# An expert loop written out tile by tile, with one late group of attention adds

## Chip, cores and metric

The kernel runs on one core of one Trainium2 chip. The metric is the time of one execution on the device, in microseconds; runs are compared by their medians.

## What is computed

The reference takes 2048 token rows of 256 values and adds two branches to them, both fed by the layer-normed rows:

```python
xn = layernorm(x)
# linear attention, 16 heads, per batch of 1024 rows
q = k = elu(heads(xn @ Wqk + bqk));  v = heads(silu(xn @ Wv + bv));  u = silu(xn @ Wu + bu)
att = (u * layernorm(q @ (k.T @ v), ln_g, ln_b)) @ Wo + bo
# mixture of experts, 8 experts, the two best of each row, hidden width 512
ffn = sum over the two experts e of  gate_e * ((silu(xn @ w1[e].T) * (xn @ w3[e].T)) @ w2[e].T)
out = x + att + ffn
```

Every matrix product is made of three fp16 products (high x high, high x low, low x high), so values are kept as a high and a low half.

## The kernel before, in words

**First part (to 115 us).** Rows are normed, the router picks two experts for each row, and GpSimd (Pool) scatters the rows to an HBM buffer `slots`, sorted by expert and padded to whole tiles of 128 rows. There are ST = 39 tiles at most, and for each tile one expert. The attention's keys and values are summed meanwhile. `out` is filled with `x` by a DMA.

**The expert tiles (from 115 us).** For tile t:
- SyncE (SP) loads the tile transposed with `load_x` (a DMA transpose into one of four buffers `xg`).
- TensorE computes `hidden(t)`: 12 products of 512 columns each into the banks `ps_a` and `ps_b`. It reads the tile's expert number into a register first (`expert_of`).
- ScalarE takes silu of `ps_a`; VectorE multiplies (`h_mul`); ScalarE and VectorE make the high and low halves (`h_hi`, `h_lo`); SP turns them with a DMA transpose into `hT`.
- TensorE computes `down(t)`, two tiles later in its order: 12 products of 256 columns.
- ScalarE scales the rows by their gates, from the metadata that SP loads, and writes them to a row place `ysb` (`y_out`). There are four row places and four metadata places.
- Pool adds the row place to the rows of `out` with an indirect, accumulating DMA (`add_expert`, line 455). Each add waits for the add of two tiles earlier, and for all adds of earlier experts (`added_before`), since two tiles of different experts can hold the same token.

ScalarE writes a row place again only when its earlier add has landed, and SP loads metadata again only then too.

**The attention pairs.** For each of NP = 8 pairs of token tiles: TensorE's `q_kv` (12 products of 128 columns, bank `ps_c1`), VectorE's `center` (layer norm: statistics, a Newton inverse root of eleven tiny operations, scaling), halves on ScalarE and VectorE, TensorE's `turn` (8 transposing products, `ps_c0`), scaling by `y_norm`, the gate product `z_mul`, halves, TensorE's `project` (12 products of 256 columns, `ps_c1`), and `finish`, which leaves the result in SBUF over the pair's part of `uT`. Pool adds a pair to `out` with an accumulating DMA of 256 KB (`add_attention`, line 464).

**The order.** Each engine's program is one step of four tiles and one pair. Steps 0 and 1 are written out; steps 2 to 4 and 5 to 8 are two hardware loops; tiles 36 to 38 are written out behind them. In the loops the tile's number is a register, so addresses such as that of `kT` in `q_kv` are computed by register operations. Pool adds the first four pairs behind the first loop (after tile 19) and the other four behind the second (after tile 35), each time after all earlier expert adds have landed, and it starts the next expert add when the pairs have landed. `hold` is a wait followed by an increment of a semaphore that nothing reads.

Of the kernel before, what the change touches and what calls it, by code (L numbers as in the profile page):

```python
# [28 lines left out]
I32 = mybir.dt.int32  # L29
ALU = mybir.AluOpType  # L30
# [3 lines left out]
P = 128  # L34
# [30 lines left out]
NEWTON = 3  # L65
ROUTE_WORDS = 3 * TT * E + 2 * TOPK * TT * E + 6 * TT + TOPK * TT + E * TT + 5 * E + E * E \
# [4 lines left out]
def build(nc, x, wattn, wexp, params, bias_rows, out):  # L71
    ctx = ExitStack()
    with ctx:  # L73
# [85 lines left out]
        meta = [view(stage, 1024 + 4 * r, [2]) for r in range(4)]  # L159
# [3 lines left out]
        ysb = [view(stage, 4112 + 256 * r, [D]) for r in range(2)]  # L163
        hT = [view(stage, 4624 + 512 * r, [2 * IC, P], F16) for r in range(2)]
        ysb += [view(area, 3072 + 256 * r, [D]) for r in range(2)]
# [104 lines left out]
        def is_first(s):  # L270
            return isinstance(s, int) and s == 0

        def fin(p):
            return uT[:, bass.ds(p * KD * 2 * P, KD * 2 * P)]

        def hold(eng, semaphore, value):


            eng.wait_ge(semaphore, value)
            eng.sem_inc(held, 1)  # L280
# [9 lines left out]
        STEPS = [(2, NP // BATCHES + 1, 0), (NP // BATCHES + 1, NP + 1, 1)]  # L290
        TAIL = range(4 * (NP + 1), ST)
# [4 lines left out]
        def _(sp):  # L296
# [31 lines left out]
            def load_x(t, r, first=False):  # L328
                if not first:
                    hold(sp, b_done, t - 3)  # L330
                sp.dma_start_transpose(
                    xg[r], slots16[bass.ds(t, 1), :, 0:2 * D].rearrange("a p c -> (a p) c")
                ).then_inc(xg_loaded[r], 16)

            def slot_step(t, visit2, r, first=False, more=True):
                r2 = r % 2
                hold(sp, hl_ready, t + 1)
                if not (first and r < 2):
                    hold(sp, y_done, t - 1)
                sp.dma_start_transpose(hT[r2], h16[r2][:, :, :].rearrange("p h i -> p (h i)")  # L340
                                       ).then_inc(hT_done[r2], 16)
                if more:
                    load_x(t + 3, (r + 3) % 4, first and r == 0)
                if not first:
                    hold(sp, y_added[r2], 16 * visit2)
                sp.dma_start(meta[r], slot_tiles[:, bass.ds(t, 1), D:ROW].rearrange("p a c -> p (a c)")
                             ).then_inc(meta_loaded[r], 16)
            for r in range(3):
                load_x(r, r, True)
            transpose_k(3)  # L350
            for r in range(4):
                slot_step(r, r // 2, r, first=True)
            with sp.Fori(1, NP + 1) as s:
                for r in range(4):
                    slot_step(4 * s + r, 2 * s + r // 2, r)
            for t in TAIL:
                slot_step(t, t // 2, t % 4, more=t + 3 < ST)
# [5 lines left out]
        def _(pool):  # L363
# [82 lines left out]
            def added_first(t, i):  # L446
                return pool.value_load(added_before[0:1, i, bass.ds(t, 1)], min_val=16, max_val=16 * (ST + 1))  # L447

            def add_expert(t, visit2, r):

                hold(pool, y_ready, t + 1)
                for i in range(2):
                    hold(pool, y_added[i], added_first(t, i))
                hold(pool, y_added[r % 2], 16 * (1 + visit2))
                g.indirect_dma_start(out, bass.IndirectOffsetOnAxis(ap=meta[r][:, 0:1].bitcast(I32), axis=0),  # L455
                                     ysb[r], None, compute_op=ALU.add).then_inc(y_added[r % 2], 16)
# [10 lines left out]

            def step(s):
                for r in range(4):
                    add_expert(4 * s + r, 2 * s + r // 2, r)  # L470
            pool.wait_ge(slot_ready, 3)
            step(0)
            step(1)
            for i, (lo, hi, b) in enumerate(STEPS):
                with pool.Fori(lo, hi) as s:
                    step(s)
                add_attention(i * NP // 2, (i + 1) * NP // 2, 4 * hi)
            for t in TAIL:
                add_expert(t, t // 2, t % 4)

        @block.scalar
        def _(act):
# [127 lines left out]
            def silu(t, r2):  # L610
                act.wait_ge(a_done, t + 1)
                wait(act, h_ready, t - 1)
                a.activation(s32[r2], ps_a[r2][:], ACT.Silu, scale=1.0 / SCALE).then_inc(s_ready, 1)  # L613

            def h_hi(t, r2, visit2):
                act.wait_ge(h_ready, t + 1)
                wait(act, hT_done[r2], 16 * visit2)
                a.activation(h16[r2][:, 0, :], h32[r2], ACT.Copy).then_inc(hh_ready, 1)  # L618

            def y_out(t, r, r2, visit):  # L620
                act.wait_ge(y_done, t + 1)
                act.wait_ge(meta_loaded[r], 16 * (visit + 1))
                if not (isinstance(visit, int) and visit == 0):
                    act.wait_ge(y_added[r2], 16 * (2 * visit + r // 2))
                a.activation(ysb[r], ps_y[r2][:, 0:D], ACT.Copy, scale=meta[r][:, 1:2]  # L625
                             ).then_inc(y_ready, 1)

            def u_gates(p):

                pair = uT[:, bass.ds(p * KD * 2 * P, KD * 2 * P)]  # L630
                if is_first(p):
                    act.wait_ge(uT_ready, KD * NP)
                a.activation(pair, pair, ACT.Silu).then_inc(gates_ready, 1)

            def n_hi(p):
                act.wait_ge(n_ready, 2 * (p + 1))
                if is_first(p):
# [15 lines left out]

            def step(s, b):
                t = 4 * s
                p = None if is_first(s) else s - 1
                silu(t, 0)
                h_hi(t, 0, 2 * s)
                if p is not None:
                    u_gates(p)  # L660
                    y_out(t - 2, 2, 0, s - 1)
                silu(t + 1, 1)
                if p is not None:
                    n_hi(p)
                h_hi(t + 1, 1, 2 * s)
                if p is not None:
                    y_out(t - 1, 3, 1, s - 1)
                silu(t + 2, 0)
                h_hi(t + 2, 0, 2 * s + 1)
                y_out(t, 0, 0, s)  # L670
                if p is not None:
                    y_norm(p)
                    z_hi(p)
                silu(t + 3, 1)
                h_hi(t + 3, 1, 2 * s + 1)
                y_out(t + 1, 1, 1, s)
            act.wait_ge(w_lo, E - 1)
            step(0, 0)
            step(1, 0)
            for lo, hi, b in STEPS:  # L680
                with act.Fori(lo, hi) as s:
                    step(s, b)
            for t in TAIL:
                silu(t, t % 2)
                h_hi(t, t % 2, t // 2)
                y_out(t - 2, (t - 2) % 4, t % 2, (t - 2) // 4)
            for t in range(ST - 2, ST):
                y_out(t, t % 4, t % 2, t // 4)

        @block.vector  # L690
        def _(dve):
# [264 lines left out]
            def h_mul(t, r2):  # L956
# [3 lines left out]
                v.scalar_tensor_tensor(h32[r2], ps_b[r2][:], 1.0 / SCALE, s32[r2],  # L960
                                       ALU.mult, ALU.mult).then_inc(h_ready, 1)

            def h_lo(t, r2):
                dve.wait_ge(hh_ready, t + 1)
                v.tensor_tensor(h16[r2][:, 1, :], h32[r2], h16[r2][:, 0, :], ALU.subtract  # L965
                                ).then_inc(hl_ready, 1)

            def center(p):

                dve.wait_ge(o_done, p + 1)  # L970
                if is_first(p):
# [3 lines left out]
                for j in range(2):  # L975
                    hold(dve, c_stats, 2 * p + j + 1)
# [3 lines left out]
                      newton[:, 1, 0:2], EPS, c_rstd, p)  # L980
                for j in range(2):
# [8 lines left out]
            def z_mul(p):  # L990
                dve.wait_ge(yT_ready, 2 * (p + 1))
                dve.wait_ge(gates_ready, p + 1)
                v.tensor_tensor(z32, yT[:, :, :].rearrange("p c t -> p (c t)"),
                                uT[:, bass.ds(p * KD * 2 * P, KD * 2 * P)], ALU.mult).then_inc(z_ready, 1)
# [5 lines left out]
            def finish(p):  # L1000
                dve.wait_ge(f_done, p + 1)
                v.scalar_tensor_tensor(fin(p).rearrange("p (j d) -> p j d", d=D),
                                       ps_c1[:, :].rearrange("p (j d) -> p j d", d=D), 1.0 / SCALE,
                                       o_bias[:].unsqueeze(1).broadcast_to([P, 2, D]),
                                       ALU.mult, ALU.add).then_inc(fin_ready, 1)

            def step(s, b):
                t = 4 * s
                p = None if is_first(s) else s - 1
                h_mul(t, 0)  # L1010
                h_lo(t, 0)
                if p is not None:
                    center(p)
                h_mul(t + 1, 1)
                h_lo(t + 1, 1)
                if p is not None:
                    n_lo(p)
                h_mul(t + 2, 0)
                h_lo(t + 2, 0)
                if p is not None:  # L1020
                    z_mul(p)
                    z_lo(p)
                h_mul(t + 3, 1)
# [267 lines left out]
```

## Time and profile before

| | |
|---|---|
| runs | 328.94, 332.66, 335.66 us (median 332.66) |
| profiled execution | 330.59 us, span 328.7 us |
| mean granted TensorE clock | 0.907 |
| busy, share of the span | TensorE 74%, VectorE 56%, ScalarE 47%, Pool 46% |
| DMA | 48.98 MB, mean 149 GB/s |

The profile is of one execution; its times are counted from the first instruction. A row of the timeline has the start, the duration, the engine and line, the tiles written and read, and in brackets how long the engine had been idle and what ended that. Matmuls are pipelined: the distance of two starts is their price, and the duration of a row holds the pipeline's end too. The rows on which the prediction rests stand below.

### The profile page before, as it was taken

The numbers are of one execution on the slowest core, as the hardware profiler recorded it, in microseconds if no ns is written. First come the engines' busy times: TensorE is split into PE (matmuls) and PEld (weight loads), VectorE is DVE, ScalarE is ACT, GpSimd is POOL, SyncE is SP. The second block draws the span as 40 slices with busy tenths as digits, with TensorE's granted clock in tenths as the row PEclk, the third lists the DMA queues.
The fourth block names the chain that finished last, engine by engine and source line by source line (L and its number), as shares of the span: only waits on it lengthen the run. The fifth ranks groups of instructions, "written<-read, shape, count | busy, mean of one in ns | idle before, by whom it ended". The sixth has DMA issues, their size and how long they took to land. (4 is left out here: it accounts for less than half of the span.)

```text
span 328.7 us, 6702 instructions
## 1 busy us (share of the span) xinstructions
PE 242.3 (74%) x1656; PEld 150.2 (46%) x1657; DVE 182.8 (56%) x433; ACT 154.2 (47%) x288; POOL 149.8 (46%) x129
## 2 busy tenths in 40 slices
PE   0239996899340098999999999999678999997100
PEld 0127554365240034666566656666335566664100
DVE  4897999869830013565747656575714765633000
ACT  2968858969460023454454536454324453633000
POOL 5382388888877300333233333236053424243631
PEclk9999899599955569999999999999997999999955
DMA  7999934268923246869786876769948868688922
GB/s 214 381 429 428 418 133 100 83 165 290 213 99 113 80 96 117 119 106 128 109 131 97 125 114 97 125 101 123 170 57 123 124 112 127 93 134 95 128 34 32
DMA packets 89991, 48.98 MB, mean 149 GB/s; under 512 B 78098, under 2 KB 87314, under 8 KB 88788
## 3 DMA queue, kind: packets, MB, share of 16 engines
q1 hardware_dynamic: 80020, 33.36, 44.6%
q0 software_dynamic: 9952, 15.38, 25.8%
q8 instruction: 10, 0.16, 0.2%
q14 instruction: 9, 0.07, 0.1%
HBM read 18.01 MB, written 15.38 MB: 102 GB/s over the span
## 5 line engine op out<-in xcount | busy, mean ns | idle before, releaser
L1167 PE MATMUL bank<-regions 128*128 x468 | 109.8, 386 | 26.3 <-DMA regions<-slots 22.4
L1167 PEld LDWEIGHTS bank<-regions 128*128 128x128 f16 x468 | 44.6, 99 | 78.4 <-issue 32.8
L455 POOL DMA_INDIRECT out<-regions x20 | 32.4, 1620 | 75.0 <-issue 57.3
L1180 PE MATMUL bank<-regions 128*128 x468 | 58.8, 276 | 8.4 <-DMA regions<-regions 8.4
L1180 PEld LDWEIGHTS bank<-regions 128*128 128x128 f16 x468 | 45.9, 99 | 23.3 <-issue 10.4
L960 DVE SCALAR_TENSOR_TENSOR regions<-bank,regions 128x512 f32<-128x512 f32 x39 | 26.8, 686 | 53.5 <-PE bank L1167 53.5
L455 POOL DMA_INDIRECT out<-area,regions x19 | 29.5, 1553 | 58.9 <-issue 43.9
L426 POOL DMA_INDIRECT slots<-xrow,slot x32 | 42.4, 1326 | 12.8 <-issue 9.4
L613 ACT ACTIVATE regions<-bank 128x512 f32<-128x512 f32 x39 | 23.1, 592 | 50.5 <-PE bank L1167 49.5
L618 ACT ACTIVATE regions<-regions 128x512 f16<-128x512 f32 x39 | 24.6, 630 | 40.5 <-DVE regions L960 40.5
L965 DVE TENSOR_TENSOR regions<-regions 128x512 f16<-128x512 f32 x39 | 27.2, 696 | 28.3 <-ACT regions L618 28.3
L1088 PE MATMUL bank<-wa,xT 128*128 128x512 f16 x96 | 26.4, 417 | 0.0
L766 DVE SCALAR_TENSOR_TENSOR regions<-regions 128x3072 f16<-128x3072 f32 x7 | 23.5, 3353 | 0.0
L523 ACT ACTIVATE regions<-regions 128x3072 f16<-128x3072 f32 x8 | 22.2, 2775 | 2.2 <-issue 1.1
L1051 PE MATMUL bank<-ident,xrow 128*128 128x128 f16 x64 | 9.3, 298 | 16.5 <-POOL xrow L410 15.8
L1120 PE MATMUL bank<-area 128*128 128x128 f32 x64 | 11.9, 333 | 7.1 <-ACT area L557 6.6
L1120 PEld LDWEIGHTS bank<-area 128*128 128x128 f32 x64 | 11.2, 242 | 10.0 <-ACT area L557 8.6
L426 POOL DMA_INDIRECT slots<-padrow,padslot x7 | 14.0, 1998 | 2.1 <-issue 2.1
L1088 PEld LDWEIGHTS bank<-wa,xT 128*128 128x128 f16 x96 | 8.6, 103 | 12.9 <-issue 6.4
L625 ACT ACTIVATE regions<-bank,regions 128x256 f32<-128x256 f32 x20 | 9.3, 464 | 9.1 <-DMA regions<-slots 6.2
L1051 PEld LDWEIGHTS bank<-ident,xrow 128*128 128x128 f16 x64 | 5.4, 127 | 17.8 <-issue 10.0
L640 ACT ACTIVATE area<-area 128x512 f16<-128x512 f32 x8 | 5.0, 630 | 17.3 <-DVE area L982 17.3
(146 smaller groups left out, 316.3 us busy)
## 6 DMA issues: line engine op xcount, KB each, us to landing
regions<-wexp SPq DMA_DIRECT2D x8, 1536.0 KB, 21.3
out<-xT POOLq DMA_DIRECT2D x8, 256.0 KB, 6.6
area<-x SPq DMA_DIRECT2D x2, 768.0 KB, 7.9
regions<-wattn SPq DMA_DIRECT2D x1, 1032.0 KB, 10.7
out<-padrow POOLq DMA_DIRECT2D x1, 896.0 KB
regions<-slots SPq DMA_TRANSPOSE x39, 2.9
regions<-regions SPq DMA_TRANSPOSE x39, 3.4
regions<-slots SPq DMA_DIRECT2D x39, 1.0 KB, 2.2
```

Of the source, the lines that this page charges most:

```text
L426: return g.indirect_dma_start(slots, bass.IndirectOffsetOnAxis(ap=index, axis=0), row, None)
L455: g.indirect_dma_start(out, bass.IndirectOffsetOnAxis(ap=meta[r][:, 0:1].bitcast(I32), axis=0), ysb[r], None, compute_op=ALU.add).then_inc ...
L523: a.activation(w16[:, e, 0, :], raw(e), ACT.Copy, scale=SCALE).then_inc(w_hi, 1)
L613: a.activation(s32[r2], ps_a[r2][:], ACT.Silu, scale=1.0 / SCALE).then_inc(s_ready, 1)
L618: a.activation(h16[r2][:, 0, :], h32[r2], ACT.Copy).then_inc(hh_ready, 1)
L766: v.scalar_tensor_tensor(w16[:, e, 1, :], regions[:, (e + 2) * WCOLS:(e + 3) * WCOLS], SCALE, w16[:, e, 0, :], ALU.mult, ALU.subtract).the ...
L960: v.scalar_tensor_tensor(h32[r2], ps_b[r2][:], 1.0 / SCALE, s32[r2], ALU.mult, ALU.mult).then_inc(h_ready, 1)
L965: v.tensor_tensor(h16[r2][:, 1, :], h32[r2], h16[r2][:, 0, :], ALU.subtract).then_inc(hl_ready, 1)
L1088: last = mm(ps_qv[r][:], xT[:, t, KD * d + k, :], wa16[:, w, k * AC + WQ:k * AC + WQ + 2 * D], start=False, stop=(k == KD - 1 and n == 2))
L1120: last = mm(ps_kv[c][:, 0:P], kv32[r][:, c * P:(c + 1) * P], kv32[r][:, D + c * P:D + (c + 1) * P], start=start, stop=stop, skip_group_che ...
L1167: last = mm(bank_[:], xg[r][:, KD * d + k, :], w16[:, bass.ds(e, 1), w, at:at + I].rearrange("p a c -> p (a c)"), start=(k == 0 and n == 0 ...
L1180: last = mm(ps_y[r2][:, 0:D], hT[r2][:, IC * d + c, :], w16[:, bass.ds(e, 1), w, at:at + D].rearrange("p a c -> p (a c)"), start=(c == 0 a ...
```

## The change

The loops go: every engine's program is written out tile by tile, with the numbers of tiles and pairs as constants. A pair now begins with every third tile (2, 5, ..., 23), and its parts are spread over four tiles by `phase`: `q_kv` and `center` with tile t, `turn` and `z_mul` with t + 2, `project` and `finish` with t + 3. `q_kv` and `turn` go ahead of their tile's `hidden`. `project` writes `ps_c0` and no longer `ps_c1`, so `turn` waits for `finish` of the pair before, and `q_kv` for its scaled rows. All eight pairs are added to `out` in one group, behind the add of tile 26 and ahead of that of tile 27. There are eight row places, which lie in `xrow` (free by then), and 39 metadata places, so metadata loads wait for nothing. The increments of `held` go, except for two in each add.

```diff
+RING = 8
+PAIR_AT = [2 + 3 * p for p in range(NP)]
+FIN_AFTER = {PAIR_AT[NP - 1] + 4: (0, NP)}
...
+        ysb = [view(xrow_words, 256 * r, [D]) for r in range(RING)]
+        meta = view(xrow_words, 256 * RING, [ST, 2])
...
+        def phase(t, back):
+            return PAIR_AT.index(t - back) if t - back in PAIR_AT else None
...
+            for t in range(ST):                      # SP
+                turn_h(t)
+                if t + 3 < ST:
+                    load_x(t + 3)
+                load_meta(t)
...
+            def add_expert(t):                       # Pool
+                pool.wait_ge(y_ready, t + 1)
+                for i in range(2):
+                    pool.wait_ge(y_added[i], added_first(t, i))
+                    pool.sem_inc(held, 1)
+                pool.wait_ge(y_added[t % 2], 16 * (1 + t // 2))
+                g.indirect_dma_start(out, bass.IndirectOffsetOnAxis(ap=meta[:, t, 0:1].bitcast(I32), axis=0),
+                                     ysb[t % RING], None, compute_op=ALU.add).then_inc(y_added[t % 2], 16)
...
+            for t in range(ST):
+                if t in FIN_AFTER:
+                    add_attention(*FIN_AFTER[t], t)
+                add_expert(t)
...
+                if t >= RING:                        # ScalarE, y_out
+                    act.wait_ge(y_added[t % 2], 16 * (2 + (t - RING) // 2))
...
+            for t in range(ST + 2):                  # ScalarE
+                if phase(t, 2) is not None:
+                    y_norm(phase(t, 2))
+                if t < ST:
+                    silu(t)
+                if phase(t, 1) is not None:
+                    u_gates(phase(t, 1))
+                if phase(t, 2) is not None:
+                    z_hi(phase(t, 2))
+                if t < ST:
+                    h_hi(t)
+                if phase(t, 0) is not None:
+                    n_hi(phase(t, 0))
+                if t >= 2:
+                    y_out(t - 2)
...
+            for t in range(ST):                      # VectorE
+                if phase(t, 0) is not None:
+                    center(phase(t, 0))
+                if phase(t, 2) is not None:
+                    z_mul(phase(t, 2))
+                h_mul(t)
+                if phase(t, 0) is not None:
+                    n_rows(phase(t, 0))
+                h_lo(t)
+                if phase(t, 0) is not None:
+                    n_lo(phase(t, 0))
+                if phase(t, 2) is not None:
+                    z_lo(phase(t, 2))
+                if phase(t, 3) is not None:
+                    finish(phase(t, 3))
...
+            for t in range(ST + 2):                  # TensorE
+                if phase(t, 0) is not None:
+                    q_kv(phase(t, 0))
+                if phase(t, 2) is not None:
+                    turn(phase(t, 2))
+                if t < ST:
+                    hidden(t)
+                if phase(t, 3) is not None:
+                    project(phase(t, 3))
+                if t >= 2:
+                    down(t - 2)
```

## Rows read from the trace of the kernel before

**Rows 1.** Chain that ended last: start us, us, what.
```profile
306.67 7.21 DMA out<-xT
```

**Rows 2.** Timeline, Pool, tiles 35 to 38 and the second group.
```profile
300.00 1.55 POOL L455 DMA_INDIRECT out<-area,regions  x1 [2.31 <-DMA out<-area,regions]
304.44 4.96 POOL L464 DMA_DIRECT2D out<-xT  x4 [2.90 <-issue]
316.38 1.66 POOL L455 DMA_INDIRECT out<-regions  x1 [6.97 <-issue]
318.66 1.57 POOL L455 DMA_INDIRECT out<-regions  x1 [0.62 <-issue]
321.07 1.56 POOL L455 DMA_INDIRECT out<-area,regions  x1 [0.85 <-DMA out<-regions]
```

**Rows 3.** Timeline, Pool, first group; tiles 20, 22, 23, 25, 27 and 28.
```profile
225.00 4.95 POOL L464 DMA_DIRECT2D out<-xT  x4 [3.13 <-issue]
239.52 1.66 POOL L455 DMA_INDIRECT out<-regions  x1 [9.56 <-issue]
...
244.24 1.55 POOL L455 DMA_INDIRECT out<-area,regions  x1 [0.87 <-DMA out<-regions]
251.31 1.58 POOL L455 DMA_INDIRECT out<-area,regions  x1 [5.52 <-issue]
...
257.05 1.55 POOL L455 DMA_INDIRECT out<-regions  x1 [1.64 <-ACT area L625]
...
265.10 1.55 POOL L455 DMA_INDIRECT out<-area,regions  x1 [4.24 <-issue]
270.29 1.71 POOL L455 DMA_INDIRECT out<-regions  x1 [3.64 <-ACT regions L625]
```

**Rows 4.** Timeline, TensorE, first group: hidden(24), hidden(27), down(25).
```profile
225.38 2.76 PE L1167 MATMUL bank<-regions 128*128 x12
...
241.32 2.75 PE L1167 MATMUL bank<-regions 128*128 x12
247.57 2.74 PE L1180 MATMUL bank<-regions 128*128 x12 [3.50 <-DMA regions<-regions]
```

**Rows 5.** Waits, whole span: engine and line, for what: us, times, longest.
```profile
PE bank L1167 <- issue: 3.6, 7, 1.2
```

**Rows 6.** Timeline, TensorE: q_kv of pairs 0 and 1; tiles 37, 38, last down.
```profile
136.56 0.83 PE L1191 MATMUL bank<-kv,kT 128*128 128x128 f16 x12
...
154.58 1.02 PE L1191 MATMUL bank<-kv,kT 128*128 128x128 f16 x12
...
292.77 2.75 PE L1167 MATMUL bank<-regions 128*128 x12
...
296.67 2.75 PE L1167 MATMUL bank<-regions 128*128 x12
299.26 1.47 PE L1180 MATMUL bank<-regions 128*128 x12
...
306.39 1.48 PE L1180 MATMUL bank<-regions 128*128 x12 [3.22 <-DMA regions<-regions]
```

**Rows 7.** Timeline, TensorE, first tiles: down(0) and hidden(3).
```profile
126.61 1.48 PE L1180 MATMUL bank<-regions 128*128 x12 [0.83 <-DMA regions<-regions]
128.75 2.76 PE L1167 MATMUL bank<-regions 128*128 x12 [0.65 <-issue]
```

**Rows 8.** Timeline, ScalarE: y_out of tile 35.
```profile
296.87 0.47 ACT L625 ACTIVATE area<-bank,regions 128x256 f32<-128x256 f32 x1
```

**Rows 9.** DMA queues, 225 to 237, then 304 to 314; last, landings of L464.
```profile
q0 software_dynamic: 1088, 1.05, 66.4%
q1 hardware_dynamic: 3633, 0.82, 47.2%
...
q0 software_dynamic: 1088, 1.05, 79.5%
...
DMA to landing us min/median/max: 4.4/6.6/9.6
```

More of the change, by code:

```diff
@@ L268, in wait @@
                 eng.wait_ge(semaphore, value)
-        def is_first(s):
-            return isinstance(s, int) and s == 0
         def fin(p):
[L274 to L280, printed above, removed]
+            return uT[:, p * KD * 2 * P:(p + 1) * KD * 2 * P]
         x_tiles = x.rearrange("(t p) d -> p t d", p=P)
@@ L326, in _, with load_x, load_meta, turn_h @@
             sp.wait_ge(w_lo, E - 2)
[L328 to L349, printed above, removed]
-            transpose_k(3)
[L351 to L357, printed above, removed]
+            def load_x(t):
+                wait(sp, b_done, t - 3)
+                sp.dma_start_transpose(xg[t % 4], slots16[t, :, 0:2 * D]).then_inc(xg_loaded[t % 4], 16)
+            def load_meta(t):
+                sp.dma_start(meta[:, t, :], slot_tiles[:, t, D:ROW]).then_inc(meta_loaded[t % 4], 16)
+            def turn_h(t):
+                sp.wait_ge(hl_ready, t + 1)
+                wait(sp, y_done, t - 1)
+                sp.dma_start_transpose(hT[t % 2], h16[t % 2][:, :, :].rearrange("p h i -> p (h i)")
+                                       ).then_inc(hT_done[t % 2], 16)
+            for t in range(3):
+                load_x(t)
+            transpose_k(3)
+            for t in range(ST):
[3 more added lines that the diff above has]
+                load_meta(t)
             for i in range(2):
@@ L953, in _, with h_mul @@
             kv_lo(1)
-            def h_mul(t, r2):
+            def h_mul(t):
                 dve.wait_ge(b_done, t + 1)
@@ L975, in center @@
                 for j in range(2):
[L976 removed]
+                    dve.wait_ge(c_stats, 2 * p + j + 1)
                     v.bn_aggr(mv2[:, j, :], stats2[:, j, :]).then_inc(c_mv, 1)
@@ L980, in center, with n_rows @@
                       newton[:, 1, 0:2], EPS, c_rstd, p)
+            def n_rows(p):
+                wait(dve, nl_ready, p)
                 for j in range(2):
@@ L1155, in expert_of, with hidden @@
             def expert_of(t):
-                return pe.value_load(tile_expert[0:1, bass.ds(t, 1)], min_val=0, max_val=E - 1)
-            def hidden(t, r, r2, visit):
+                return pe.value_load(tile_expert[0:1, t:t + 1], min_val=0, max_val=E - 1)
+            def hidden(t):
                 e = expert_of(t)
-                pe.wait_ge(xg_loaded[r], 16 * (visit + 1))
-                for bank_, col, done, taken in ((ps_a[r2], W1, a_done, s_ready), (ps_b[r2], W3, b_done, h_ready)):
+                pe.wait_ge(xg_loaded[t % 4], 16 * (t // 4 + 1))
+                for bank_, col, done, taken in ((ps_a[t % 2], W1, a_done, s_ready), (ps_b[t % 2], W3, b_done, h_ready)):
                     wait(pe, taken, t - 1)
@@ L1183, in down, with q_kv @@
                 last.then_inc(y_done, 1)
-            def q_kv(p, b):
-                wait(pe, fin_ready, p)
+            def q_kv(p):
+                b = p // (NP // BATCHES)
+                if p == 0:
+                    pe.wait_ge(kT_done, 16 * (TT // CH))
+                    pe.wait_ge(kv_ready, BATCHES)
+                wait(pe, n_ready, 2 * p)
                 for j in range(2):
@@ L1199, in turn @@
                 pe.wait_ge(nl_ready, p + 1)
-                wait(pe, yT_ready, 2 * p)
+                wait(pe, fin_ready, p)
                 for c in range(KD):
@@ L1246, in _ @@
             pe.wait_ge(uT_ready, 2 * NP)
-            step(0, 0)
-            step(1, 0)
-            for lo, hi, b in STEPS:
-                with pe.Fori(lo, hi) as s:
-                    step(s, b)
-            for t in TAIL:
-                hidden(t, t % 4, t % 2, t // 4)
-                down(t - 2, t % 2, (t - 2) // 2)
-            for t in range(ST - 2, ST):
-                down(t, t % 2, t // 2)
+            for t in range(ST + 2):
[9 more added lines that the diff above has]
+                    down(t - 2)
 def kernel(**inputs):
```

161 lines of the change are left out of this document (27 added, 134 removed).

## Prediction

> **What bounds the kernel now.** I read the chain that ended last first, then the Pool rows at the end of the span, then TensorE's rows, then the DMA queues.
>
> The chain holds no matmul. It runs from an expert add over the second attention group (7.21 us of transfer behind the last two issues) to the last expert adds [rows 1]. TensorE's last matmul ends at 306.39 + 1.48 = 307.87 [rows 6]; the span is 328.7 us. So 20.8 us at the end belong to Pool: the second group starts at 304.44, its last transfer lands at 306.67 + 7.21 = 313.88, the next add starts 2.5 us later at 316.38, and three adds go out by 321.07 [rows 1, 2]. From there to the end of the span 7.6 us pass.
>
> The same group costs a second time in the middle. It starts at 225.00 and the next add at 239.52 [rows 3]. With four row places, ScalarE may not write tile 24's rows until tile 20's are added, and SyncE holds its transposes behind the same count; TensorE's down product of tile 25 starts only at 247.57 after 3.5 us of idling [rows 4]. A smaller loss is spread over the loop: TensorE idles 3.6 us in seven pieces ahead of a hidden product for "issue" alone [rows 5], mostly behind the q product, whose operand address the loop computes in registers.
>
> **The change, part by part.** The sum follows Pool's path, in the span of the profiled execution.
>
> *TensorE up to tile 28.* A plain tile costs 296.67 - 292.77 = 3.90 us, its hidden product 299.26 - 296.67 = 2.59. Four tiles and one pair take 154.58 - 136.56 = 18.02, so a pair costs 2.42 [rows 6]. The pair's products are the same eight sets as before, only closer together. The first q product goes ahead of tile 2's hidden product and lies in the 0.83 us for which TensorE waits on the first transpose [rows 7]; if that cover is gone it costs its own 0.83 at most. Tile 3 starts at 128.75 as now [rows 7]; tile 28 at 128.75 + 25 x 3.90 + 8 x 2.42 - 0.8 = 244.8. I take nothing for the loop gaps, since the operand addresses are now constants: the one written-out pair of before (the step that begins at 136.56) shows none, the rows with gaps are in the loops. Its other bound is the 3.6 us of [rows 5], which would push everything behind by as much. Down of tile 25, which starts at 247.57 now [rows 4], would start behind hidden(27) at 244.8 - 3.90 + 2.59 = 243.5, with all pairs done and not six of them. What is won here is won for Pool too, because the group waits for tile 26.
>
> The pair's longest wait, the centring on VectorE (statistics and a chain of eleven tiny operations), stands ahead of the tile's own h_mul now and behind TensorE's q product. It runs beside the 2.59 us hidden product, so h_mul, and with it that tile's transpose, comes later, by an estimate of a microsecond; down of that tile follows two tiles (7.8 us) later, which covers it. I cost it at nothing. The metadata loads no longer wait for the adds, so on SyncE's queue the transposes behind them wait for less.
>
> *The group's start.* Down of tile 26 starts at 244.8 + 2.59 and takes 1.48; y_out takes 0.47 [rows 8]: 249.3. From the end of a y_out (296.87 + 0.47) to its add at 300.00 are 2.66, from that add to the group 4.44 [rows 2, 8]. So the add of tile 26 starts at 252.0 and the group at **256.5**. All eight pairs are finished by tile 26.
>
> *The group's length.* Before shows four pairs, not eight. The first transfer lands 4.4 us after its issue at the best [rows 9]. Four took 313.88 - 304.44 = 9.4 us with nothing beside them, 1.68 for each further pair; and 239.52 - 2.5 - 225.00 = 12.0 us beside the transposes, 2.53 for each further pair. Eight give 16.2 or 22.1 us. The new group lies beside tiles 31 to 36, whose transposes go on, so it is nearest to the first group: **22.1**, landing at 278.6, next add at 281.1.
>
> *The twelve adds behind it.* This is what comes late next. During the group TensorE goes on, and the eight places let it: y_out of tile 35 needs tile 27's add landed, at some 285, and it is due then. But Pool then has tiles 27 to 38 to add. An add waits for the add of two tiles earlier: 321.07 - 316.38 = 4.7 for two in a quiet machine, 257.05 - 251.31 = 5.7 in a busy one [rows 2, 3]. A tile that begins a new expert waits for all adds of the experts before: 270.29 - 265.10 = 5.2, or 251.31 - 244.24 = 7.1 when a backlog is being added [rows 3]. By the reference's routing of these inputs (493, 530, 498, 573, 514, 515, 497, 476 rows) tiles 28 and 32 are such. So 27 to 28: 5.2; to 29: 2.3 [rows 2]; to 31: 5.2; to 32: 5.2; to 34, 36 and 38: 3 x 5.0. Together **32.9** (31.5 with all rows quiet, 39.4 with all busy). The last add starts at 314.0.
>
> *The end.* 328.7 - 321.07 = 7.6 behind the last add, as now [rows 2]: a span of **321.6**, 7.1 less than before.
>
> *What TensorE does meanwhile.* Tile 38 would start at 283.8 and TensorE end 11.2 later, as now [rows 6], at 295.0. In the 12 us of the first group it took 241.32 - 225.38 = 15.9 us for three tiles and two parts of a pair, at most 12.9 by the prices above, so it lost 3.0 [rows 4]; in 22 us that is 5.6. Its last rows are ready at about 301, their add could start at 304, ten microseconds ahead of Pool's 314.0. So stalls of up to ten microseconds behind tile 28 cost nothing, and stalls ahead of tile 28 cost in full.
>
> So of 20.8 us at the end and 8 in the middle, the change gives back most to a backlog: one long group late in the kernel, with a serial chain of adds behind it.
>
> **The rivals.**
>
> *The group runs at its quiet speed* (0.20). For it: the software queue got 66.4% of the engines beside the transposes' 47.2%, not so far from its 79.5% alone [rows 9]. Against: the first group took 12.0, not 9.4. With quiet adds too: 256.5 + 16.2 + 2.5 + 31.5 + 7.6 = 314.3.
>
> *Pool keeps up and TensorE sets the end* (0.04): 295.0 + 5.6 for TensorE, 0.5 for y_out, 2.66 and 7.6: 311.4. Group and adds would have to take 44.8 together, less than the 47.7 of the quiet rows.
>
> *The transposes keep half of the engines for as long as the group lasts, and the adds behind it stay at their busy prices* (0.16, the slower side). Four pairs alone used 79.5% of 10 us, so 7.95 us of all engines, eight 15.9. Both queues together had 113.6% beside each other [rows 9]; half of that makes the group 28.0 us. The Trainium skill says the like of the mechanism: its page "DMA: Bandwidth & Descriptors", section "Queues, rings and completion order", has each DMA engine go round between the queues that have work, a packet at a time. By that rule the half holds whenever both have work; the trace agrees only in part, 66.4 against 47.2. Then 256.5 + 28.0 + 2.5 + 39.4 + 7.6 = 334.0. It decides from the point where group and adds exceed 328.7 - 256.5 - 2.5 - 7.6 = 62.1 us; my sum has 55.0, this one 67.4. For it: the new group is twice as long, and the tiles beside it hold no pair, so a transpose pair comes every 3.9 us.
>
> *The written-out code doesn't run without gaps* (0.05): the 3.6 us of [rows 5] or more stay ahead of tile 28, 325.2 and up.
>
> **How the numbers follow.** The profiled execution has 330.59 us for its span of 328.7, so 1.9 lie around it; 321.6 gives 323.5, a ratio of 0.9785. Against the median of the three runs, 332.66, that is 325.5. On the same scale the quiet group is at 318, TensorE's bound at 315, half engines at 338, the gaps at 329. A measurement of this kernel tells some 2% from no change (its three runs span 2%), and the forecast is at 2.15%, close to that. The forecast has 0.55; about a third of that is beyond 2%, as most of what I costed at nothing can only add. Faster: 0.18 + 0.20 + 0.04 = 0.42. Slower by over 2% (above 339): 0.07 from the half engines, 0.03 from the rest, 0.10. The range leaves out the lower edge of the quiet group with TensorE's bound, and the upper half of the slower rival: 317 to 336.
>
> **What would show it.** Tile 28's hidden product near 245 and no idling of TensorE behind a q product; one group of eight Pool transfers starting near 256 and the next add near 281; row places never full for long; twelve adds in some 33 us, with Pool busy or waiting on its own landings to the end, and TensorE done some 13 us before the last add. The chain that ended last should again hold no matmul. I am wrong if TensorE idles ahead of tile 28 (the denser pairs then wait somewhere), if the group takes under 17 or over 26 us, or if adds behind the group go out faster than 2.3 us apart.

## Result and the profile after

The changed kernel takes 319.15 us (median of four runs, 317.68 to 320.35) beside 331.09 for the kernel before (four runs, 328.94 to 335.66): a ratio of 0.964, interval 0.956 to 0.972. Run again later, it gave 317.92 (median of five) and 0.965 (0.958 to 0.971). So it is faster by some 3.6%. The time lies inside the range, but the forecast was 2.15%, and the likeliest of its three readings was a change within 2%; that reading was wrong. Two traced executions further down, of the changed kernel run again and of the kernel with fewer passes, were disturbed and went into no ratio and no comparison of traces.

In the traces of one execution each, 330.59 us became 320.33, the span 328.7 became 318.5. Pool's timeline after, from the add of tile 26 to the last (start us, us, engine, line, operation, and in brackets the idle time ahead of it and what ended that). L441 is the expert add, L450 the attention add; the rows answer to [rows 2, 3]:

```profile
249.55 1.56 POOL L441 DMA_INDIRECT out<-xrow  x1 [2.20 <-DMA out<-xrow]
253.96 9.89 POOL L450 DMA_DIRECT2D out<-xT  x8 [2.85 <-DMA out<-xrow]
277.74 1.66 POOL L441 DMA_INDIRECT out<-xrow  x1 [13.88 <-issue]
283.48 1.90 POOL L441 DMA_INDIRECT out<-xrow  x1 [4.09 <-DMA out<-xrow]
285.69 1.57 POOL L441 DMA_INDIRECT out<-xrow  x1 [0.30 <-issue]
...
291.83 1.55 POOL L441 DMA_INDIRECT out<-xrow  x1 [0.83 <-DMA out<-xrow]
297.38 1.56 POOL L441 DMA_INDIRECT out<-xrow  x1 [4.00 <-DMA out<-xrow]
...
310.88 1.56 POOL L441 DMA_INDIRECT out<-xrow  x1 [0.48 <-DMA out<-xrow]
```

There is one group, at 253.96; the next add comes 23.8 us later; twelve adds follow in 33.1; behind the last one 7.6 us pass, as before. Two of the gaps (4.09 and 4.00) stand ahead of tiles 28 and 32, which begin a new expert.

TensorE's timeline after: L1114 is the hidden product (tiles 3, 28, 34, 38), L1127 the down product (tiles 31 and 38). The rows answer to [rows 4, 6, 7]:

```profile
126.30 2.76 PE L1114 MATMUL bank<-regions 128*128 x12 [0.68 <-issue]
242.65 2.75 PE L1114 MATMUL bank<-regions 128*128 x12
...
275.00 2.74 PE L1127 MATMUL bank<-regions 128*128 x12 [5.77 <-DMA regions<-regions]
277.54 4.29 PE L1114 MATMUL bank<-regions 128*128 x12
...
295.20 2.75 PE L1114 MATMUL bank<-regions 128*128 x12
...
303.39 1.69 PE L1127 MATMUL bank<-regions 128*128 x12 [2.47 <-DMA regions<-regions]
```

Up to tile 28 there is no stall: 242.65 - 126.30 = 116.35, forecast 116.05. Ten tiles without a pair take 39.0; from tile 28 to tile 38 pass 52.55. So TensorE loses 13.5 us beside and behind the group. The 5.77 us ahead of 275.00 are one late transpose. After that idling the granted clock (0.50 in the view below) is at the lower of its two levels, 1.2 GHz, until 280.6, and the hidden product at 277.54 takes 4.29 us in place of 2.75. The view by stretches, from 273.8 to 280.6 (length, busy us of TensorE, of its weight loads, VectorE, ScalarE, Pool, with the number of instructions; granted clock, DMA share, GB/s):

```profile
273.80:280.60 6.80, 5.59 (x20) 2.92 (x21) 0.69 (x1) 1.36 (x3) 1.66 (x1) 0.50 0.90 101
```

The chain that ended last isn't what I forecast. Before, it held no matmul [rows 1]; after, its shares by engine (page) and two of its longest pieces (start us, us, what; 239 to 318) are:

```profile
PE 50%; POOL 18%; DMA 12%; DVE 9%; issue 6%; POOLq 2%; SPq 1%; ACT 0%; DVEq 0%
```

```profile
260.66 14.20 DMA regions<-regions
...
300.95 0.48 ACT xrow L603
```

It runs through TensorE and through a transpose that took 14.2 us to land, and passes to Pool's sequencer where ScalarE's y_out of tile 37 ends (301.43). By this reading TensorE's stalls set the end. The rows say otherwise. At 301.4 Pool is at the add of tile 34, not of tile 37; these are the y_out of tiles 34 and 38, and the add of tile 34:

```profile
291.42 0.47 ACT L603 ACTIVATE xrow<-bank,xrow 128x256 f32<-128x256 f32 x1 [0.41 <-DMA xrow<-slots]
...
305.12 0.47 ACT L603 ACTIVATE xrow<-bank,xrow 128x256 f32<-128x256 f32 x1 [3.70 <-PE bank L1127]
```

```profile
301.81 1.56 POOL L441 DMA_INDIRECT out<-xrow  x1 [0.30 <-issue]
```

Tile 34's rows are ready at 291.89 and added 9.9 us later; the last rows are ready at 305.6 (305.12 + 0.47), and their add starts only at 310.88, behind the landings of the adds ahead of it. None of the twelve adds behind the group starts less than 5.3 us behind its y_out. Two runs below take TensorE's work and Pool's group away in turn.

The DMA queues from 254 to 276 (packets, MB, busy time as a share of 16 engines), to be held against [rows 9]:

```profile
q0 software_dynamic: 2176, 2.10, 72.1%
q1 hardware_dynamic: 5135, 1.16, 56.2%
```

### The profile page after: what moved, and what is told of

Its sections match the earlier page's. It is cut to its first block, busy times and chain, and to the rows that moved or that the text cites. A ratio compares the mean times of both kernels' runs of the same rounds, so it can differ in the third digit from the quotient of the medians.

```text
span 318.5 us, 5874 instructions
## 1 busy us (share of the span) xinstructions
PE 240.6 (76%) x1656; PEld 149.4 (47%) x1656; DVE 182.2 (57%) x433; ACT 156.5 (49%) x288; POOL 148.7 (47%) x128
## 4 chain that ended last, share of the span: by engine, by line
PE 50%; POOL 18%; DMA 12%; DVE 9%; issue 6%; POOLq 2%; SPq 1%; ACT 0%; DVEq 0%
PE bank L1114 29%; POOL slots L411 17%; PE bank L1127 14%; DMA regions<-regions 5%; PE bank L1165 3%; DMA area<-x 3%; DMA regions<-slots 3%; DVE kT L689 2%; PE bank L1142 2%; PE bank L1154 1%; POOLq L432 1%; DVE area L812 1%; DMA slots<-xrow,slot 1%; DVE wa L695 1%; DVE stats L677 1%
## 5 line engine op out<-in xcount | busy, mean ns | idle before, releaser
L1114 PE MATMUL bank<-regions 128*128 x468 | 110.1, 386 | 26.9 <-DMA regions<-slots 24.4
L441 POOL DMA_INDIRECT out<-xrow x39 | 62.0, 1589 | 128.0 <-issue 67.1
L1114 PEld LDWEIGHTS bank<-regions 128*128 128x128 f16 x468 | 45.4, 100 | 77.4 <-issue 32.2
L1127 PE MATMUL bank<-regions 128*128 x468 | 59.0, 277 | 8.9 <-DMA regions<-regions 8.4
L1127 PEld LDWEIGHTS bank<-regions 128*128 128x128 f16 x468 | 45.8, 99 | 22.3 <-issue 11.5
L596 ACT ACTIVATE regions<-regions 128x512 f16<-128x512 f32 x39 | 24.6, 630 | 62.2 <-DVE regions L917 55.9
L411 POOL DMA_INDIRECT slots<-xrow,slot x32 | 41.3, 1290 | 12.8 <-issue 9.4
L603 ACT ACTIVATE xrow<-bank,xrow 128x256 f32<-128x256 f32 x39 | 18.3, 470 | 11.3 <-PE bank L1127 8.3
L1067 PE MATMUL bank<-area 128*128 128x128 f32 x64 | 11.1, 311 | 4.6 <-ACT area L535 4.6
L998 PEld LDWEIGHTS bank<-ident,xrow 128*128 128x128 f16 x64 | 5.3, 125 | 18.4 <-issue 10.5
L1067 PEld LDWEIGHTS bank<-area 128*128 128x128 f32 x64 | 10.3, 219 | 7.6 <-ACT area L535 5.8
L395 POOL TENSOR_TENSOR xrow<-kT,xrow 128x256 f16<-128x256 f32 x13 | 8.8, 696 | 8.8 <-ACT xrow L471 8.8
L1165 PE MATMUL bank<-wa,area 128*128 128x256 f16 x96 | 11.8, 273 | 0.0
## 6 DMA issues: line engine op xcount, KB each, us to landing
out<-padrow POOLq DMA_DIRECT2D x1, 896.0 KB, 11.3
```

The costliest lines, as they stand in the source:

```text
L411: return g.indirect_dma_start(slots, bass.IndirectOffsetOnAxis(ap=index, axis=0), row, None)
L596: a.activation(h16[t % 2][:, 0, :], h32[t % 2], ACT.Copy).then_inc(hh_ready, 1)
L1067: last = mm(ps_kv[c][:, 0:P], kv32[r][:, c * P:(c + 1) * P], kv32[r][:, D + c * P:D + (c + 1) * P], start=start, stop=stop, skip_group_che ...
L1114: last = mm(bank_[:], xg[t % 4][:, KD * d + k, :], w16[:, bass.ds(e, 1), w, at:at + I].rearrange("p a c -> p (a c)"), start=(k == 0 and n ...
L1127: last = mm(ps_y[t % 2][:, 0:D], hT[t % 2][:, IC * d + c, :], w16[:, bass.ds(e, 1), w, at:at + D].rearrange("p a c -> p (a c)"), start=(c ...
```

## Experiments

My theory was that the end belongs to Pool: the start of the group, its length, the chain of adds behind it. The rivals: the written-out code brings the gain without the new plan; the eight places bring it; or TensorE's stalls set the end, as the chain says. Each edit is against the changed kernel. "Loss" is what TensorE needs from hidden(3) to hidden(38) beyond 35 x 3.90 + 8 x 2.42 - 0.8 = 155.1 us, the forecast's prices: before 12.8, after 13.8.

**Written-out code, with the four places, the spacing of pairs and the two groups of before.**

```diff
-RING = 8
-PAIR_AT = [2 + 3 * p for p in range(NP)]
-FIN_AFTER = {PAIR_AT[NP - 1] + 4: (0, NP)}
+RING = 4
+PAIR_AT = [4 + 4 * p for p in range(NP)]
+FIN_AFTER = {20: (0, 4), 36: (4, NP)}
...
 def load_meta(t):
+    if t >= RING:
+        sp.wait_ge(y_added[t % 2], 16 * (2 + (t - RING) // 2))
```

> The written-out code with the old plan: pairs with every fourth tile, two groups of four behind tiles 19 and 35, four row places, metadata loads held back by the adds. Theory A (Pool's groups and adds set the end, the code form is worth only the 3.6 to 5 us of gaps in the loops): 324 to 327 us, a ratio near 0.98, with the stall of TensorE behind the first group (down product some 3.5 us late) and the 20 us behind TensorE's end as before. Theory B (the written-out code itself is the gain): 319 to 321 us, as in the changed kernel.

322.89 us, ratio 0.977 (0.971 to 0.983): between the two expectations. So some 2.3% come without the closer pairs, the single group and the eight places. The run isn't the loops alone: it keeps the change's order of the parts inside a pair (VectorE's centring ahead of the tile's own h_mul, for one), `project`'s other bank, the increments of `held` that went and the 39 metadata places, and no run tells these from the writing out. In the view of waits TensorE's idling for "issue" ahead of the hidden product, 3.6 us in seven pieces before [rows 5], is

```profile
PE bank L1116 <- issue: 0.9, 2, 0.7
```

The loss falls from 12.8 to 8.3, and the second group starts 6.0 us earlier than in [rows 2]. Its Pool rows (L452 the attention adds, L443 the last expert add):

```profile
298.42 4.96 POOL L452 DMA_DIRECT2D out<-xT  x4 [2.90 <-issue]
...
314.12 1.56 POOL L443 DMA_INDIRECT out<-xrow  x1 [0.55 <-DMA out<-xrow]
```

**The same order with eight places.** As the run before, but RING = 8 and without the wait in load_meta: two edits in one.

> The written-out code with the old plan (pairs with every fourth tile, groups of four behind tiles 19 and 35), but eight row places and metadata loads that wait for nothing. If the row places matter for a group in mid-run, the stall behind the first group goes and with it 3 to 4 us against four places: 318.5 to 320, as fast as the whole change, which would then owe nothing to its closer pairs and its single group. If they don't, 322 to 324 as with four places.

318.80 us, 0.969 (0.960 to 0.978): as fast as the whole change, although the second group still stands at the end. The loss is 4.0 us, half of that with four places, so the group comes earlier too:

```profile
293.65 4.96 POOL L450 DMA_DIRECT2D out<-xT  x4 [3.03 <-issue]
...
309.29 1.56 POOL L441 DMA_INDIRECT out<-xrow  x1 [0.57 <-DMA out<-xrow]
```

So, against this kernel, the closer pairs and the single late group gain nothing that can be measured. They take one group off the end and put a backlog in its place.

**Four places in the changed kernel** (`RING = 4`).

> The changed kernel with four row places in place of eight. My prediction held the eight places to be needed (ScalarE would wait from tile 31 on): with TensorE blocked behind the group as in the first group of the old kernel, 4 to 8 us more, 323 to 327 us. The other reading, from the trace of the changed kernel (never more than five places in use, since TensorE itself is slowed during the group, and Pool's adds behind it set the end): within 1 us of the changed kernel, 318 to 321.

319.57 us, 0.967 (0.959 to 0.975): the same as the change. With the single group the eight places are worth nothing that can be measured. ScalarE's y_out waits for its places, yet the last one is done ahead of the last add (ScalarE's timeline, then Pool's):

```profile
283.23 0.47 ACT L603 ACTIVATE xrow<-bank,xrow 128x256 f32<-128x256 f32 x1 [5.24 <-DMA out<-xrow]
...
306.78 0.47 ACT L603 ACTIVATE xrow<-bank,xrow 128x256 f32<-128x256 f32 x1 [2.77 <-PE bank L1127]
```

```profile
256.31 9.89 POOL L450 DMA_DIRECT2D out<-xT  x8 [2.59 <-DMA out<-xrow]
279.12 1.66 POOL L441 DMA_INDIRECT out<-xrow  x1 [12.91 <-issue]
...
310.83 1.56 POOL L441 DMA_INDIRECT out<-xrow  x1 [0.59 <-DMA out<-xrow]
```

**No attention adds.** The attention branch is missing from this kernel's output.

```diff
-FIN_AFTER = {PAIR_AT[NP - 1] + 4: (0, NP)}
+FIN_AFTER = {}
...
-            sp.wait_ge(fin_added, 16 * NP)
```

> The changed kernel without the eight attention adds, so the attention branch is missing from the output. Theory A with the group as the cause of TensorE's stalls too: TensorE loses nothing between tiles 28 and 38, tile 38 starts near 281.7 and not 295.2, the last add near 296, span 303 to 305 us, time 305 to 307. Theory B (TensorE's stalls behind tile 28 have another cause, such as its own sequencer or code loading): tile 38 still starts near 295, the span is 313 to 316.

307.42 us, 0.932 (0.927 to 0.938), 0.4 us above what the first theory expected. Without the group TensorE loses 1.0 us, not 13.8, so the group causes the stalls. hidden(38) starts at 284.05 (forecast: 283.8 without stalls), and the last add follows TensorE's last product at once:

```profile
292.15 1.48 PE L1126 MATMUL bank<-regions 128*128 x12 [2.53 <-DMA regions<-regions]
```

```profile
296.24 1.56 POOL L440 DMA_INDIRECT out<-xrow  x1 [1.68 <-issue]
```

With its adds in one group the kernel stands 10 to 12 us above this floor. Since the group and the stalls go together here, the run doesn't say which of the two held up the end.

**Less TensorE work behind the group.** From tile 28 on, the hidden product makes only one of its three passes (four of twelve products), so those tiles come out at lower accuracy.

```diff
-                        for n, (w, d) in enumerate(PASSES):
+                        passes = PASSES if t < 28 else PASSES[:1]
+                        for n, (w, d) in enumerate(passes):
...
-                                      start=(k == 0 and n == 0), stop=(k == KD - 1 and n == 2))
+                                      start=(k == 0 and n == 0), stop=(k == KD - 1 and n == len(passes) - 1))
```

> The changed kernel with one of three passes in the hidden products of tiles 28 to 38 (4 of 12 matmuls), so the values of these tiles are only those of the high halves. TensorE has 1.7 us less to do in each of 11 tiles. Theory A (group and adds on Pool set the end, TensorE has 2.6 us of room in the changed kernel): 316 to 319 us, within 1% of the changed kernel. Theory B (TensorE sets the end): tile 38's rows are 8 us or more earlier and the time falls with them, 308 to 312.

317.39 us over all four executions, 0.957 (0.950 to 0.965): not to be told from the whole change. Some 19 us of TensorE's work (11 tiles x two thirds of 2.6 us) are gone from behind tile 28, and the ratio falls by 0.7 points, some 2 us, with intervals that overlap. So the chain's 50% of PE is not what a faster TensorE would give back. This fits Pool's setting the end, as the twelve adds behind their y_out have it; it takes work away, not the waits for transposes, which the run with one transfer at a time takes away.

**Two groups, the first at tile 18.**

```diff
-FIN_AFTER = {PAIR_AT[NP - 1] + 4: (0, NP)}
+FIN_AFTER = {18: (0, 5), 27: (5, NP)}
```

> The changed kernel with its pairs added in two groups, five behind tile 17 and three behind tile 26. Theory A: the second group is 9 to 10 us long and not 21.7, twelve adds of 33 us follow, the last add starts near 302, span 308 to 311, time 310 to 313. Theory B (TensorE and its transposes set the end, and a group costs them the same wherever it stands): 317 to 320 us, as in the changed kernel.

314.20 us, 0.952 (0.944 to 0.961), 1.2 us slower than the 310 to 313 expected by the theory: a narrow miss. Each group is bracketed by the adds ahead of it and behind it:

```profile
211.18 1.55 POOL L441 DMA_INDIRECT out<-xrow  x1 [2.79 <-DMA out<-xrow]
215.92 6.18 POOL L450 DMA_DIRECT2D out<-xT  x5 [3.19 <-issue]
233.77 1.66 POOL L441 DMA_INDIRECT out<-xrow  x1 [11.67 <-issue]
...
258.99 1.57 POOL L441 DMA_INDIRECT out<-xrow  x1 [2.34 <-DMA out<-xrow]
263.50 3.76 POOL L450 DMA_DIRECT2D out<-xT  x3 [2.94 <-DMA out<-xrow]
275.31 1.66 POOL L441 DMA_INDIRECT out<-xrow  x1 [8.05 <-issue]
...
305.45 1.56 POOL L441 DMA_INDIRECT out<-xrow  x1 [0.57 <-DMA out<-xrow]
```

Five pairs hold the adds up for 22.6 us, three for 16.3. Pool works its backlog off between the groups, and 5.4 us of the end go (310.88 to 305.45).

**Three groups** (`FIN_AFTER = {12: (0, 3), 21: (3, 6), 27: (6, NP)}`).

> The changed kernel with three groups: three pairs behind tile 11, three behind tile 20, two behind tile 26. Theory A (a long late group and the chain of adds behind it set the end, and the length of a group sets TensorE's loss beside it): Pool has caught up by tile 38, TensorE sets the end with some 4 us of loss, the last add starts near 300, time 308 to 312. Theory B (each group costs TensorE and Pool the same per pair, wherever it stands): as with two groups, 313 to 316.

313.80 us, 0.952 (0.944 to 0.961): a miss, since 308 to 312 was expected. TensorE's loss falls to 4.7, but the third group costs Pool nearly as much as three pairs did, and Pool still sets the end (last y_out at 297.70, last add at 303.49):

```profile
256.71 1.56 POOL L441 DMA_INDIRECT out<-xrow  x1 [1.91 <-DMA out<-xrow]
261.27 2.48 POOL L450 DMA_DIRECT2D out<-xT  x2 [3.00 <-DMA out<-xrow]
271.59 1.65 POOL L441 DMA_INDIRECT out<-xrow  x1 [7.85 <-issue]
...
303.49 1.55 POOL L441 DMA_INDIRECT out<-xrow  x1 [0.49 <-DMA out<-xrow]
```

From the add ahead to the add behind, two pairs cost 14.9 us, three 16.3, five 22.6, eight 28.2 (277.74 - 249.55). A line through two and eight is 10.5 us for a group and 2.2 for each pair in it; three and five lie within 1.1 us of it. Groups of four scatter more, from 16.1 to 20.8 over the traces, where the line gives 19.3, so it holds to some 3 us. And not all of the 10.5 is the group's: in the kernel without attention adds two expert adds follow each other in 3.8 us there (251.02 to 254.77). Splitting pays the fixed part again and wins by when it is paid.

**Pairs and groups earlier** (`PAIR_AT = [2, 5, 7, 10, 12, 15, 17, 20]`, `FIN_AFTER = {14: (0, 4), 24: (4, NP)}`).

> Pairs begin with tiles 2, 5, 7, 10, 12, 15, 17 and 20; four are added behind tile 13, four behind tile 23. Theory A: each group of four costs Pool some 19 us and TensorE 3, and 15 tiles behind the second are enough to catch up; the last add starts near 301, time 309 to 312, a little under the three groups (313.8). If the closer pairs make VectorE late (nearly 10 us of its work for two tiles and a pair in TensorE's 10.2), TensorE waits at the turn products and the time is 314 to 318.

314.21 us, 0.951 (0.947 to 0.955): no further gain, in the range of the second expectation. Pool has now nearly caught up: its last add (303.99) starts 2.3 us behind the end of the last y_out (301.22 + 0.47), and without a group 2.1. TensorE has a loss of 9.8. Whether it sets the end isn't shown, since the chain that ended last still goes over Pool's adds and holds no matmul. The last y_out, then the last add:

```profile
301.22 0.47 ACT L603 ACTIVATE xrow<-bank,xrow 128x256 f32<-128x256 f32 x1 [3.85 <-PE bank L1127]
```

```profile
303.99 1.56 POOL L441 DMA_INDIRECT out<-xrow  x1 [1.30 <-issue]
```

Pairs every second and third tile make the attention projection wait for VectorE, 0.53 us at most (three times); at the turn products, which the second expectation named, it doesn't wait.

**One transfer of the group at a time.**

```diff
-                pool.wait_ge(fin_added, 16 * p1)
+                    pool.wait_ge(fin_added, 16 * (p + 1))
```

> The changed kernel, its eight pairs added one after the other, each issued when the one before has landed. If TensorE's loss behind tile 28 (13.5 us in the changed kernel) comes from the depth of the queue in front of its transposes, one transfer at a time takes most of it away: under 5 us, no transpose over 8 us from issue to landing (14.2 before). Pool then has eight landings of some 4.8 us in a row, 38 to 42 us in place of 21.7, and if the adds behind the group set the end the time is 331 to 338 us. If TensorE sets the end, its smaller loss makes the kernel faster, 308 to 314.

336.90 us, 1.019 (1.014 to 1.025): 1.9% slower than before, 5.7% above the change. The first and the last transfer and the add behind them:

```profile
254.17 1.29 POOL L450 DMA_DIRECT2D out<-xT  x1 [3.02 <-DMA out<-xrow]
...
292.05 1.19 POOL L450 DMA_DIRECT2D out<-xT  x1 [3.65 <-DMA out<-xT]
298.41 1.66 POOL L441 DMA_INDIRECT out<-xrow  x1 [5.18 <-issue]
```

The same bytes take 42 us in place of 22, and TensorE hardly stalls: from hidden(28) at 242.79 to hidden(38) at 283.97 it loses 2.2 us in place of 13.5. The time from issue to landing of the transposes into hT between 254 and 296, in this run and then in the changed kernel:

```profile
DMA to landing us min/median/max: 3.2/3.9/5.8
```

```profile
DMA to landing us min/median/max: 3.1/4.5/14.2
```

So the stalls come from transposes that wait behind eight queued transfers, and a stall-free TensorE is worth nothing while Pool is late. The Trainium skill, page "DMA: Bandwidth & Descriptors", section "Queues, rings and completion order", has each engine go round between the queues that have work, a packet at a time. The trace neither shows this turn nor rules it out: in the 22 us of the group SyncE's queue had 5135 packets to Pool's 2176, and 56.2% of busy time where the two add up to 128.3%. But packets of unequal length would make the half of my rival wrong: Pool's took 0.721 x 22 x 16 / 2176 = 0.117 us each, SyncE's 0.562 x 22 x 16 / 5135 = 0.039. Turn by turn SyncE's queue would get a quarter of the engines, by this estimate, while both have work. No run changed the packets.

**The kernel before, once more** (one execution), for the trace's own scatter.

> The kernel before once more, one look: tile 3 at 127.5 to 129.5, first group 11.5 to 12.5 us to its last landing, span 326 to 332. If the profiled execution of before was an outlier, one of these is outside.

329.13 us, span 327.3, groups at 224.6 and 303.1, last add at 319.87. It confirms [rows 2, 3] to 1.4 us.

**The changed kernel, once more.**

> The changed kernel once more, for the scatter of its start. In the profiled execution its tile 3 began 2.45 us earlier than in the kernel before (126.30 against 128.75), and in the runs of the first experiments tile 3 began at 127.9 to 129.2. If that was luck of this execution, tile 3 begins at 127.5 to 129.5 now, tile 28 some 116.4 later, and the span follows by as much, unless group and adds are shorter: 318 to 321. If the change itself starts the tiles earlier, tile 3 stays near 126.3.

317.92 us, 0.965, as given above.

## Why the prediction came out as it did

**The sum was close; its size was 1.5% short.** Executions gave 0.964 where it gave 0.9785. In the trace the span is 318.5, not 321.6:

| term | forecast | after | four places |
|---|---|---|---|
| hidden(3) starts | 128.75 | 126.30 | 128.88 |
| from there to hidden(28) | 116.05 | 116.35 | 116.26 |
| to the group | 11.7 | 11.3 | 11.2 |
| group and restart | 24.6 | 23.8 | 22.8 |
| the twelve adds | 32.9 | 33.1 | 31.7 |
| behind the last add | 7.6 | 7.6 | 7.6 |

The run with four places has the same plan and the same span. In the first trace the missing 3.1 us are the start of the tile loop (2.45) and the group (0.8); in the second the group (1.8) and the adds (1.2). The start scatters between 125.8 and 129.2 over the traces of these kernels, with no tie to an edit that I found, so it isn't part of the change. Of the terms only the group with its restart was too dear in both traces, by 0.8 to 1.8. That the twelve adds came to 33.1 where 32.9 was forecast is in part luck: 27 to 28, 29 to 31 and 31 to 32 took 1.8 us more together, 32 to 34 and 36 to 38 1.5 less, and the last three distances are 2.0, under the 2.3 that the prediction named as a sign of being wrong. The traced pair gives 320.33 / 330.59 = 0.969; where the last half per cent lies, to 0.964, no trace shows, and the scatter of executions (317.7 to 320.4 after, 328.9 to 335.7 before) is large enough for it.

**The step that failed is in "How the numbers follow".** I put two thirds of the forecast's chance inside 2%, "as most of what I costed at nothing can only add". The whole interval of the result (0.956 to 0.972) lies beyond 2%. None of those items added anything that shows: from hidden(3) to hidden(28) passed 0.3 us more than in the sum, and TensorE's rows name no idling between tile 3 and tile 28; h_mul behind the centring and the metadata loads left no trace on Pool's path. And the terms that I did price were taken from rows with other work beside them, so their errors lay below as well as above. At 2.15% the sides of the 2% line should have had equal chances at least.

**Pool sets the end: right,** shown by the adds, which start 5.3 us and more behind their y_out, by the kernel with fewer passes (some 2 us for 19 us of work) and by the one with one transfer at a time (TensorE hardly stalls, Pool is later, and so is the end). That the chain would hold no matmul was wrong.

**"Stalls of up to ten microseconds behind tile 28 cost nothing": right, but by little.** TensorE lost 13.5, where 5.6 was forecast. The step scaled the first group's loss by its length, 3.0 x 22/12. Eight queued transfers hold a transpose for 14.2 us. Before, the longest stall near the group was 3.5 [rows 4]. The last add could have started some 2.7 us behind its y_out (305.12 + 0.47), at 308.2, so only 2.6 of the ten microseconds were left, and TensorE was done 5.8 us before the last add, not 13.

**"During the group TensorE goes on, and the eight places let it": wrong in its second half.** Four places give the same time. Under the old plan eight places with metadata loads that wait for nothing do help, by 4.8 us of the last add (314.12 against 309.29), since there TensorE's pace decides when the second group may start; the ratios' intervals (0.971 to 0.983, 0.960 to 0.978) overlap, so the traces carry that more than the times.

**The written-out code was undervalued.** I took the 3.6 us of [rows 5] as a risk and its going as a matter of course inside tile 28's start. With what else the first run keeps, it gives 2.3%: 0.9 us of that idling are left, TensorE loses 4.5 us less, and the last add comes 7.0 us earlier than in [rows 2]. That the rows with gaps are in the loops was not quite so. Of the seven, five (2.7 us) stand behind the q product in the loops, but the 0.65 us ahead of tile 3 stand in written-out code [rows 7], and stand there after too (0.68). Behind the q product the idling adds up to 2.7 and 4.0 us in the two traces of the kernel before, and to 0.65 at most in a written-out one (two groups). The Trainium skill, page "Runtime: NRT & Kernel Launch", section "Instruction fetch mechanics", says that a taken branch breaks the engine's prefetch and can stall it. The runs agree in so far as this idling all but went with the loops; but the gaps stand in the middle of a step and not at its start, and constant operand addresses came in the same edit, so no run here tells the two apart.

**The rivals.** The quiet group (16.2 us) didn't come; the group took 21.7: its last transfer, issued at 259.1, landed 16.6 us later, at 275.7 (landings of its eight transfers):

```profile
DMA to landing us min/median/max: 4.8/9.8/16.6
```

Half the engines for the transposes (28 us) didn't come either: it was the transposes that gave way. TensorE's bound comes near only with the groups moved earlier.

**Better than both kernels:** two or three groups, or earlier ones, at 314 us (0.951 to 0.952), some 1.3% below the change. Only the interval of the earlier groups (0.947 to 0.955) lies clear of the change's; those of two and three groups (0.944 to 0.961) overlap it. What is open: why the three differ so little, how much of the 2.3% is the loops', and where the tile loop's start gets its 3 us of scatter.

## What to carry to other kernels

When one engine issues a batch of large transfers and a serial chain behind it, the price is that engine's time from the last small item ahead to the first behind; put the batch where the backlog can still be worked off, and split it only as far as the fixed cost (here 10.5 us a group) allows. A chain of last releasers that runs through an engine's stalls isn't yet a bound: look for slack at the point where the chain changes engines (is the item that starts there the one that just became ready?), and take work away to test it. A run that writes a loop out isn't about the loop alone if it keeps other parts of the change. And when a forecast lies on the line between two readings, ask of every term you left unpriced whether it really has only one sign.

## What I had not expected of the hardware

- Transfers queued on Pool's queue hold up those of SyncE's queue, by far more than their share of busy time (72.1% and 56.2%) suggests: a transpose that lands in 3.1 us at the least took 14.2 behind eight queued transfers; with one at a time in flight the longest took 5.8.
- A group of attention adds keeps Pool from one expert add to the next for some 10.5 us before its first pair counts, where 3.8 pass without a group: two pairs in two groups would cost some 25 us (2 x 12.7, an estimate from that line, which holds to some 3 us), in one they cost 14.9.
- After 5.8 us of waiting, TensorE ran its next two sets of products at the lower clock level: a down product in 2.74 us in place of 1.47, a hidden product in 4.29 in place of 2.75.
